# Four graphs per core through four attention and graph layers: a fixed list of 605 steps in another order

## The chip, the cores and the metric

One Trainium2 chip, all 8 cores. Every core runs the same program on its own 4 of the 32 graphs and never speaks to another core. The metric is the device time of the slowest core in microseconds, median over runs.

## The reference

Four layers in a row, over 32 graphs of 256 nodes with 256 features (x) and a sparse 256 x 256 adjacency (adj, 0 or 1, diagonal set). All float32. With its setup code left out:

```python
# layer 0: pre-norm attention with 8 heads of 32, bias from the adjacency, then an MLP
nx = ln(x, ln1);  q, k, v = nx @ wq + bq, nx @ wk + bk, nx @ wv + bv
attn = softmax(q @ k.T / sqrt(32) + where(adj > 0, 0.1 * adj * adj, -inf))
x1 = x + (attn @ v) @ wo + bo
x = x1 + gelu(ln(x1, ln2) @ w1 + b1) @ w2 + b2          # 256 -> 1024 -> 256
# layer 1: 8 heads, post-norm
q, k, v = x @ Wq + bq, x @ Wk + bk, x @ Wv + bv
x = ln(x + (softmax(where(adj == 0, -inf, q @ k.T / sqrt(32))) @ v) @ Wo + bo)
# layer 2: one head of 256, post-norm, no biases on q, k, v
x = ln(x + (softmax(where(adj == 0, -inf, (x @ Wq) @ (x @ Wk).T / 16)) @ (x @ Wv)) @ Wo + bo)
# layer 3: mean over the neighbours of each of 4 edge labels, then a gated update
agg = concat([(adj == d) / (sum(adj == d) + eps) @ x for d in 1..4])
out = relu(agg @ Wd.T + bd)
r = sigmoid(out @ Wri.T + bri + x @ Wrh.T + brh);  z = sigmoid(out @ Wzi.T + bzi + x @ Wzh.T + bzh)
n = tanh(out @ Wni.T + bni + r * (x @ Wnh.T + bnh))
return ln((1 - z) * n + z * x)
```

## The kernel before, in words

A graph is one tile of 2 x 128 rows by 256 columns. A core works on two graphs at a time, slot 0 and slot 1, in two turns: graphs 0 and 1, then 2 and 3. The two slots run offset to each other, so that products of one slot lie beside the norms and softmaxes of the other, and slot 0 of the second turn begins while slot 1 of the first is still in its last layers.

Products are split into a high and a low part for precision: every operand is a high half (WH, tTh, hh) and a rest (WL, tTl, hl), and TensorE (PE) forms high x high, high x low and low x high (`products`, L1242, the lines L1245, L1247, L1252). The high parts are made by ScalarE (ACT) as it copies from PSUM or by GpSimd (POOL) with `split` and `high`, the low parts by VectorE (DVE) in steps whose names end in `_low`. All transposes run on PE against an identity.

The work is a list of 605 steps, STEPS (L78 to L183), each a tuple: a name, the slot, and what distinguishes it (the layer or weight, the head, the part). Every engine walks this one list (`walk`, L429) and, at each step in which it has a part, issues that part. So the list fixes the order on each of the five queues (PE, DVE, ACT, POOL, and SyncE, which issues every DMA), and nothing else does. An engine waits within a step on semaphores for what the step needs from the others; how often a step has been met (`Tally`, L197) gives the value to wait for. Nothing behind a waiting instruction on the same queue can pass it.

The steps that are spoken of below:

- Start (SyncE and DVE): `load_x`, `load_adj`, `load_cols` (bias columns, L487), `load_ln` (the first layer norm's rows, L491), `load_first` (q0, k0, v0), `load_second` (o0, the other rows, w1), `load_ring` (the first two weights of a two-slot ring). `gains` prepares bias columns on DVE (L900 to L909).
- A norm: `stats` (DVE, L989 to L996), then POOL raises to the power -0.5 (L604), `centre` (DVE, L1013) and `norm` (DVE, L1023), each in two halves; then `turn` transposes on PE (L1347), ACT copies the high part and `turn_low` (L1030) makes the low one.
- Attention with 8 heads: `qk`, `qk_low`, `v`, then `pair` i (PE, L1382) for heads 2i and 2i+1; `score` h adds the mask bias and takes the row maximum on DVE (L1051), then ACT exponentiates (L783); `turn_p` h transposes the probabilities on PE (L1395) into one PSUM bank, and ACT copies it out (L753) before the next `turn_p` may begin; `pv` multiplies four heads (L1412). `recip` and `recip_turn` bring the reciprocal row sums, `heads` scales, `proj` projects (its sum on DVE at L1096, or L1093 for vo2).
- Mask preparation: `prep_copy`, `prep_bias`, `prep_mask` on POOL, `prep_edge` (L960), `prep_zero` (L965), `keeps` and `count` on DVE.
- MLP: `up` (gelu on ACT, L803), `up_low`, `down`, `mlp_sum`. `fold2` multiplies pairs of layer 2's weights (L1329).
- Layer 2: `a2`, `score2`, `turn_p2`, `z2`, `z2_low` (L1146), `proj` vo2. Layer 3: `turn_adj`, `masks`, `wd`, `wd_low`, `agg`, `turn_out`, `relu`, `relu_low`, `gates_hid`, `gates_out`, `gates`, `cand`, `turn_back` (L1596), a last norm ("fin") and `store`.

The norms are named by where they stand: "in" (first norm of layer 0), "mid" (ahead of the MLP; its transposes are ("turn", s, "norm")), "l1", "l2" and "fin". The code that gives the list its meaning:

```python
        def walk(e, tally, ops):
            for step in STEPS:
                tally.enter(step)
                if step[0] in ops:
                    ops[step[0]](*step[1:])
```

## Time and profile before

| | |
|---|---|
| median of 3 runs | 384.13 us (383.67 to 385.95) |
| the profiled execution's own time | 383.91 us |
| its span on the slowest core (core 5) | 381.8 us |
| spans of the 8 cores | 374.1 to 381.8 us |
| mean granted TensorE clock of the cores | 0.935 to 0.971 |
| moved by DMA | 13.32 MB, 35 GB/s on average |

The profile is of one execution on all 8 cores, read on the slowest core. PE is the engine with the most busy time, but the load is spread: DVE is busy for two thirds, ACT for over half. A busy share over the whole span says little here, since layer follows layer with other limits; the views by time, and what each idle stretch of PE waited for, say more. The granted clock is the share of full speed at which PE was let run; it lies at one of two levels at any moment, so a mean between them is a mixture. DMA matters in the first 22 us, when most of the weights come in, and little afterwards.

### The profile page before, as it was taken

How to read it: one execution, taken by the hardware profiler on the slowest of the kernel's cores; microseconds unless marked ns; L12 is line 12 of the kernel's file. 1: busy time of each engine (PE TensorE's matmuls, PEld its weight loads, DVE VectorE, ACT ScalarE, POOL GpSimd, SP SyncE). 2: the span in 40 equal slices, each digit the busy share in tenths (PEclk: the TensorE clock that was granted, in tenths of full speed). 3: DMA queues.
4: the chain of work that ended last, by engine and by line, in shares of the span. 5: the costliest groups of instructions: out<-in, count | busy, mean ns of one | idle time of the engine just before them, and what ended most of it. 6: DMA issues, size and time to landing. Idle time of an engine off the chain costs nothing. (4 is left out here: it accounts for less than half of the span.)

```text
span 381.8 us, 7341 instructions; the slowest of 8 cores (374.1 to 381.8 us)
## 1 busy us (share of the span) xinstructions
PE 329.6 (86%) x2670; PEld 289.8 (76%) x2670; DVE 254.3 (67%) x768; ACT 208.2 (55%) x538; POOL 138.7 (36%) x164
## 2 busy tenths in 40 slices
...
DMA packets 7763, 13.32 MB, mean 35 GB/s; under 512 B 816, under 2 KB 3888, under 8 KB 7600
## 3 DMA queue, kind: packets, MB, share of 16 engines
...
q8 instruction: 21, 0.34, 0.3%
...
## 5 line engine op out<-in xcount | busy, mean ns | idle before, releaser
L783 ACT ACTIVATE S<-S,nmax 128x256 f32<-128x256 f32 x128 | 63.6, 499 | 14.4 <-DVE nmax L1051 13.9
L604 POOL TENSOR_TENSOR rstd<-rstd,power 128x2 f32<-128x2 f32 x20 | 16.2, 808 | 137.3 <-DVE rstd L996 137.3
L1051 DVE CUSTOM_DVE_ANT_0 S<-bank,nb 128x256 f32<-128x256 f32 x128 | 47.6, 419 | 12.2 <-PE bank L1382 12.0
L1245 PE MATMUL bank<-tTh,WH 128*128 128x256 f32 x176 | 50.8, 315 | 3.6 <-DVE WL L915 3.1
L1395 PE MATMUL bank<-ident,S 128*128 128x128 f32 x256 | 42.2, 286 | 8.4 <-ACT PT L753 6.3
L753 ACT ACTIVATE PT<-bank 128x512 f32<-128x512 f32 x64 | 37.7, 589 | 20.6 <-PE bank L1395 18.6
L1247 PE MATMUL bank<-tTh,WL 128*128 128x256 f32 x176 | 48.4, 302 | 0.0
L1245 PEld LDWEIGHTS bank<-tTh,WH 128*128 128x128 f32 x176 | 36.9, 210 | 7.1 <-issue 5.1
L1395 PEld LDWEIGHTS bank<-ident,S 128*128 128x128 f32 x256 | 29.2, 143 | 16.8 <-ACT PT L753 9.9
L1247 PEld LDWEIGHTS bank<-tTh,WL 128*128 128x128 f32 x176 | 37.0, 210 | 0.0
L1245 PE MATMUL bank<-WH,tTh 128*128 128x256 f32 x120 | 32.6, 303 | 2.1 <-ACT tTh L753 1.9
L661 POOL TENSOR_SCALAR hh<-hf 128x512 fp32r<-128x512 f32 x19 | 12.2, 641 | 54.8 <-ACT hf L803 25.4
L1247 PE MATMUL bank<-WL,tTh 128*128 128x256 f32 x120 | 30.8, 288 | 0.0
L1252 PE MATMUL bank<-tTl,WH 128*128 128x256 f32 x176 | 30.2, 296 | 0.0
L1100 DVE TENSOR_TENSOR hl<-hf,hh 128x512 fp32r<-128x512 f32 x19 | 15.4, 816 | 18.8 <-POOL hh L661 18.8
L1245 PEld LDWEIGHTS bank<-WH,tTh 128*128 128x128 f32 x120 | 23.3, 194 | 4.9 <-issue 2.1
L1252 PEld LDWEIGHTS bank<-tTl,WH 128*128 128x128 f32 x176 | 26.3, 205 | 0.0
L1382 PE MATMUL bank<-kh,qh 32*128 32x256 f32 x128 | 22.1, 341 | 4.5 <-DVE kl L1039 3.1
L1347 PE MATMUL bank<-ident,nx 128*128 128x128 f32 x64 | 14.0, 328 | 12.0 <-DVE nx L1023 11.9
L598 POOL TENSOR_TENSOR WL<-rc,WH 128x512 fp32r<-128x512 f32 x18 | 23.8, 1320 | 1.5
L783 ACT ACTIVATION_READ_ACCUMULATOR S<-S,nmax 128x1 f32 x128 | 24.2, 189 | 0.0
L1247 PEld LDWEIGHTS bank<-WL,tTh 128*128 128x128 f32 x120 | 23.5, 196 | 0.0
...
## 6 DMA issues: line engine op xcount, KB each, us to landing
rc<-weights SPq DMA_DIRECT2D x22, 256.0 KB, 2.7
...
adjb<-adj SPq DMA_DIRECT2D x4, 256.0 KB, 2.9
xin<-x SPq DMA_DIRECT2D x4, 256.0 KB, 4.1
out<-res_y SPq DMA_DIRECT2D x4, 256.0 KB, 2.2
S<-weights SPq DMA_DIRECT2D x3, 256.0 KB, 7.7
...
```

The lines of the kernel that those rows point to most:

```text
L598: e.tensor_tensor(lo, part, f32(hi), ALU.subtract).then_inc(split_lo, 1)
L604: e.tensor_tensor(rstd[:, s, :], rstd[:, s, :], power[:, :], ALU.pow).then_inc(rstd_ok, 1)
L753: e.activation(dst, src, ACT.Copy).then_inc(done, 1)
L783: e.activation(S[:, h % SLOTS, r, :], S[:, h % SLOTS, r, :], ACT.Exp, bias=nmax[:, h % SLOTS, r:r + 1], scale=-1.0, accum_out=rsum[:, r, h ...
L1051: e.tensor_tensor_reduce(S[:, h % SLOTS, r, :], halved(h % 2)[:, r, :], nbias[s][a][:, r, :], 1.0, 3.3e38, ALU.add, ALU.min, nmax[:, h % S ...
L1100: tt(half_lo(t)[:, slot, :], half_f(t)[:, slot, :], f32(half_hi(t)[:, slot, :]), ALU.subtract).then_inc(done, 1)
L1245: e.matmul(dst, lh, rh, start=first and n == 0, stop=False, skip_group_check=True)
L1247: e.matmul(dst, *other, start=False, stop=False, skip_group_check=True)
L1252: ins = e.matmul(dst, *low, start=False, stop=last and n == len(terms) - 1, skip_group_check=True)
L1347: ins = e.transpose(halved(bk(t, 4))[:, c, r * P:r * P + P], rows[:, s, r, c * P:c * P + P], ident[:, :])
L1382: ins = e.matmul(halved(one % 2)[:, r, :], left[p:p + HD, s, c, r * P:r * P + P], right[p:p + HD, s, c, :], start=n == 0, stop=n == 2)
L1395: ins = e.transpose(halved(2)[:, k, r * P:r * P + P], S[:, h % SLOTS, r, k * P:k * P + P], ident[:, :])
```

## The change

The 605 tuples of STEPS stand in another order. Each tuple is there as often as before, the code that carries a step out is the same, and no size, buffer or semaphore differs. The table has one line more, so that every line number behind it is one higher. Two lines of the diff, the beginning of the table:

```diff
-    ("first", "q0"), ("first", "k0"), ("load_adj", 0, 0), ("load_cols",), ("prep_copy", 0), ("load_x", 0, 0),
+    ("load_x", 0, 0), ("load_first", "k0"), ("load_ln",), ("stats", 0, "in"), ("load_cols",), ("gains",),
```

What this does to the queues is seen at three places.

SyncE, the beginning of its queue: each row is a DMA, or several alike in a row. Before (adjb: adjacency of a slot, colv: bias columns, xin: x of a slot, rowv 128x512: the first layer norm's rows, S: q0, k0 and v0, PT: o0, rowv 128x3072: all other rows, hf and res_y: w1):

```order
1 L541 DMA adjb<-adj 128x2x256
2 L487 DMA colv<-cols 128x34
3 L550 DMA xin<-x 128x2x256
4 L491 DMA rowv<-rows 128x512
5 L483 DMA S<-weights 128x512 x3
6 L550 DMA xin<-x 128x2x256
7 L483 DMA PT<-weights 128x512
8 L500 DMA rowv<-rows 128x3072
9 L502 DMA hf<-weights 128x1024
10 L502 DMA res_y<-weights 128x1024
11 L541 DMA adjb<-adj 128x2x256
```

and now (rc: the ring):

```order
1 L551 DMA xin<-x 128x2x256
2 L484 DMA S<-weights 128x512
3 L492 DMA rowv<-rows 128x512
4 L488 DMA colv<-cols 128x34
5 L542 DMA adjb<-adj 128x2x256
6 L484 DMA S<-weights 128x512
7 L542 DMA adjb<-adj 128x2x256
8 L551 DMA xin<-x 128x2x256
9 L484 DMA S<-weights 128x512
10 L514 DMA rc<-weights 128x512 x2
```

The columns moved from second to fourth, the adjacency of slot 0 from first to fifth, k0 from among the three weights to second; q0 is now sixth, and the second slot's adjacency and x come ahead of o0, the other rows and w1.

DVE in the first turn, where slot 1 ends layer 1 (norm "l1") while slot 0 of the second turn is in its first attention. L1051 is a half of `score`. Before:

```order
273 L1096 TENSOR_TENSOR res_y<-bank,res_y 128x512
274 L989 BN_STATS st<-res_y 128x6 x2
275 L993 BN_AGGR mv<-st 128x2 x2
276 L996 TENSOR_SCALAR rstd<-mv 128x2
277 L1013 SCALAR_TENSOR_TENSOR nx<-res_y,mv,rowv 128x256 x2
278 L1023 SCALAR_TENSOR_TENSOR nx<-nx,rstd,rowv 128x256 x2
```

and now:

```order
265 L1097 TENSOR_TENSOR res_y<-bank,res_y 128x512
266 L1052 ISA S,nmax<-bank,nb 128x256
267 L1052 ISA nmax 128x1
268 L1052 ISA S,nmax<-bank,nb 128x256
269 L1052 ISA nmax 128x1
270 L990 BN_STATS st<-res_y 128x6 x2
271 L994 BN_AGGR mv<-st 128x2 x2
272 L997 TENSOR_SCALAR rstd<-mv 128x2
273 L1052 ISA S,nmax<-bank,nb 128x256
274 L1052 ISA nmax 128x1
275 L1052 ISA S,nmax<-bank,nb 128x256
276 L1052 ISA nmax 128x1
```

The sum, statistics, `centre` and `norm` stood together before; now a whole `score` stands between the sum and the statistics and another between these and `centre`, and the row behind the last one shown, ahead of `norm`, is a `score` again.

DVE in the second turn, where slot 1 ends layer 1 and slot 0 is in layer 2 (L1146 is slot 0's `z2_low`, L1093 its `proj` vo2). Before:

```order
515 L1140 RECIPROCAL rec<-rsum 128x2
516 L1146 TENSOR_TENSOR tTl<-bank,tTh 128x512
517 L1096 TENSOR_TENSOR res_y<-bank,res_y 128x512
518 L989 BN_STATS st<-res_y 128x6 x2
519 L993 BN_AGGR mv<-st 128x2 x2
520 L996 TENSOR_SCALAR rstd<-mv 128x2
521 L1013 SCALAR_TENSOR_TENSOR nx<-res_y,mv,rowv 128x256 x2
522 L1023 SCALAR_TENSOR_TENSOR nx<-nx,rstd,rowv 128x256 x2
523 L1093 SCALAR_TENSOR_TENSOR res_y<-bank,rec,res_y 128x256 x2
```

and now:

```order
511 L1141 RECIPROCAL rec<-rsum 128x2
512 L1097 TENSOR_TENSOR res_y<-bank,res_y 128x512
513 L990 BN_STATS st<-res_y 128x6 x2
514 L994 BN_AGGR mv<-st 128x2 x2
515 L997 TENSOR_SCALAR rstd<-mv 128x2
516 L1147 TENSOR_TENSOR tTl<-bank,tTh 128x512
517 L1014 SCALAR_TENSOR_TENSOR nx<-res_y,mv,rowv 128x256 x2
518 L1094 SCALAR_TENSOR_TENSOR res_y<-bank,rec,res_y 128x256 x2
519 L1024 SCALAR_TENSOR_TENSOR nx<-nx,rstd,rowv 128x256 x2
```

`z2_low` moved from ahead of the sum to behind the statistics, and the sum of vo2 from behind `norm` to ahead of it.

Elsewhere, told in words: score 2 of slot 0 stands behind `norm` of slot 1's first norm, and score 4 of the other slot within both "mid" norms of the first turn (between `centre` and `norm` of slot 0, between statistics and `centre` of slot 1); in the second turn `masks` of slot 1 stand behind slot 0's `relu_low`; in slot 1's first MLP the exponential of score 5 stands between the gelus of `up` 2 and `up` 3; `norm` of the second turn's slot 0 and a `recip` stand ahead of the first `agg`.

## Rows read from the trace of the kernel before

**Rows 1.** Cores view: span of each core, mean granted TensorE clock.

```profile
core 5: 381.8 us, clock 0.938
...
core 7: 374.1 us, clock 0.971
```

**Rows 2.** Page, part 1: busy us (share of the span) and instructions.

```profile
PE 329.6 (86%) x2670; PEld 289.8 (76%) x2670; DVE 254.3 (67%) x768; ACT 208.2 (55%) x538; POOL 138.7 (36%) x164
```

**Rows 3.** Waits of PE: line, whom it waits for, us in total, times, longest.

```profile
PE bank L1347 <- DVE nx L1023: 11.9, 10, 3.5
PE bank L1395 <- ACT PT L753: 6.3, 9, 1.0
PE bank L1596 <- DVE res_y L1218: 4.1, 1, 4.1
```

**Rows 4.** DMA issues of the first 40 us: count, KB each, us to landing.

```profile
rowv<-rows SPq DMA_DIRECT2D x1, 256.0 KB, 5.9
```

**Rows 5.** Timeline, 0 to 10 us: start, us, engine, line, operation [idle before, releaser].

```profile
2.18 0.46 SPq L491 DMA_DIRECT2D rowv<-rows  x1
...
3.97 0.34 DVE L900 TENSOR_TENSOR halves<-colv 128x2 f32<-128x2 f32 x1 [3.97 <-DMA colv<-cols]
...
4.70 0.48 DVE L909 TENSOR_SCALAR PT<-ones,colv 128x128 f32<-128x128 f32 x2
...
8.36 0.88 DVE L1013 SCALAR_TENSOR_TENSOR nx<-xin,mv,rowv 128x256 f32<-128x256 f32 x2
```

**Rows 6.** Page, part 5: busy us, mean ns of one | idle before, releaser.

```profile
L1051 DVE CUSTOM_DVE_ANT_0 S<-bank,nb 128x256 f32<-128x256 f32 x128 | 47.6, 419 | 12.2 <-PE bank L1382 12.0
```

**Rows 7.** Timeline, 22 to 44 us, VectorE and PE.

```profile
27.23 1.91 DVE L1023 SCALAR_TENSOR_TENSOR nx<-nx,rstd,rowv 128x256 f32<-128x256 f32 x2
...
38.29 1.07 PE L1412 MATMUL bank<-PT,V 128*32 128x256 f32 x16 [0.98 <-ACT PT L753]
38.89 0.42 DVE L965 TENSOR_SCALAR nb<-adjb 128x512 f32<-128x512 f32 x1
```

**Rows 8.** Timeline, 72 to 96 us, PE.

```profile
74.77 0.66 PE L1395 MATMUL bank<-ident,S 128*128 128x128 f32 x4 [0.74 <-ACT PT L753]
...
89.71 1.97 PE L1329 MATMUL bank<-rc 128*128 128x256 f32 x8 [1.04 <-DMA rc<-weights]
...
92.95 0.66 PE L1347 MATMUL bank<-ident,nx 128*128 128x128 f32 x4
```

**Rows 9.** Timeline, 174 to 184 us; last, the windows view: length, busy of engines, PEclk.

```profile
175.91 0.69 DVE L1096 TENSOR_TENSOR res_y<-bank,res_y 128x512 f32<-128x512 f32 x1 [1.07 <-issue]
...
178.90 0.88 DVE L1023 SCALAR_TENSOR_TENSOR nx<-nx,rstd,rowv 128x256 f32<-128x256 f32 x2 [0.20 <-POOL rstd L604]
...
180.75 0.60 PE L1347 MATMUL bank<-ident,nx 128*128 128x128 f32 x4
...
170.00:182.00 12.00, 10.38 (x69) 9.32 (x67) 8.14 (x27) 5.94 (x18) 4.85 (x5) 0.72 0.10 24
```

**Rows 10.** Timeline, 314 to 322 us, VectorE and PE.

```profile
316.16 0.69 DVE L1146 TENSOR_TENSOR tTl<-bank,tTh 128x512 fp32r<-128x512 f32 x1 [0.30 <-ACT tTh L753]
...
320.01 0.88 DVE L1023 SCALAR_TENSOR_TENSOR nx<-nx,rstd,rowv 128x256 f32<-128x256 f32 x2 [0.20 <-POOL rstd L604]
320.55 1.12 PE L1347 MATMUL bank<-ident,nx 128*128 128x128 f32 x4 [2.21 <-DVE nx L1023]
```

**Rows 11.** Timeline, 144 to 150 us, POOL.

```profile
146.40 0.79 POOL L592 TENSOR_SCALAR rc<-rc 128x512 f32<-128x512 f32 x1
...
148.01 1.29 POOL L598 TENSOR_TENSOR WL<-rc,WH 128x512 fp32r<-128x512 f32 x1
```

**Rows 12.** Timeline, 345 to 350 us, PE.

```profile
347.86 0.74 PE L1252 MATMUL bank<-hl,WH 128*128 128x256 f32 x4 [1.09 <-DVE hl L1100]
```

**Rows 13.** Timeline, 93 to 98 us, ACT.

```profile
94.74 1.28 ACT L803 ACT_TABLE_LOAD   x1
96.04 0.84 ACT L803 ACTIVATE hf<-bank,colv 128x256 f32<-128x256 f32 x2
```

More of the change, by code:

```diff
@@ new lines @@
+    ("load_x", 1, 0), ("prep_copy", 1), ("qk_low", 0, 0), ("first_low", "v0"), ("first", "v0"), ("second",),
+    ("pair", 0, 0, 0), ("load_first", "v0"), ("score", 0, 0, 0), ("load_ring",), ("score", 0, 0, 1), ("v", 0, 0),
+    ("prep_edge", 1), ("stats", 1, "in"), ("load_second",), ("pair", 0, 0, 1), ("split", "w1", 3), ("centre", 1, "in"),
+    ("prep_zero", 0), ("turn_p", 0, 0, 0), ("norm", 1, "in"), ("split", "w1", 2), ("turn_p", 0, 0, 1),
+    ("split", "w2", 1), ("score", 0, 0, 2), ("turn", 1, "in"), ("score", 0, 0, 3), ("prep_bias", 1), ("pair", 0, 0, 2),
@@ new lines @@
+    ("qk_low", 0, 1), ("pair", 0, 1, 0), ("score", 0, 1, 1), ("score", 0, 1, 0), ("pv", 1, 0, 7), ("heads", 1, 0),
+    ("heads_low", 1, 0), ("fold2", 0), ("pair", 0, 1, 1), ("score", 0, 1, 2), ("turn_p", 0, 1, 0), ("score", 0, 1, 3),
+    ("proj", 1, "o0"), ("stats", 1, "mid"), ("pair", 0, 1, 2), ("score", 0, 1, 4), ("centre", 1, "mid"),
+    ("norm", 1, "mid"), ("turn_p", 0, 1, 3), ("fold2", 1), ("turn", 1, "norm"), ("turn_p", 0, 1, 1),
+    ("turn_low", 1, "norm"), ("up", 1, 0), ("turn_p", 0, 1, 2), ("up", 1, 1), ("up", 1, 2), ("down", 1, 0),
@@ new lines @@
+    ("turn_p2", 1), ("turn_p", 0, 0, 2), ("score", 0, 0, 5), ("score", 0, 0, 4), ("z2", 1), ("residual", 1, "l1"),
+    ("load_adj", 1, 1), ("z2_low", 1), ("turn_p", 0, 0, 3), ("masks", 1), ("proj", 1, "vo2"), ("pair", 0, 0, 3),
+    ("stats", 1, "l2"), ("pv", 0, 0, 3), ("turn_p", 0, 0, 5), ("centre", 1, "l2"), ("score", 0, 0, 7),
+    ("turn_p", 0, 0, 4), ("norm", 1, "l2"), ("turn", 1, "l2"), ("prep_zero", 0), ("prep_copy", 1),
+    ("turn_low", 1, "l2"), ("wd", 1, 0), ("wd", 1, 1), ("stats", 1, "in"), ("prep_edge", 1), ("turn_p", 0, 0, 7),
```

189 lines of the change are left out of this document (89 added, 100 removed), and 3 rows, old and new, of the table STEPS.

## The prediction

> **What bounds the kernel now.** The profiled execution took 383.9 us, and its slowest core's span is 381.8 [rows 1], so 2.1 us lie around the span. The median of the runs shown is 384.13, 0.2 above, so what I add to the span moves the median by as much. I first read the busy time of the engines: TensorE (PE) 329.6 us or 86%, VectorE (DVE) 254.3, ScalarE (ACT) 208.2, GpSimd (POOL) 138.7 [rows 2]. The change removes no work, so PE's own 330 us stay. What an order can move is the rest of the span, 52 us in which PE waits, and the pace at which PE runs while it is busy. Then I read who PE waits for: transposes at L1347 wait 11.9 us in ten places for the normalised rows (nx, L1023), head transposes at L1395 6.3 us for the ACT copy that frees their PSUM bank, and the last transpose 4.1 us for the end of the gates [rows 3]. So the waits stand where a chain runs PE, DVE, POOL, DVE, PE: `proj`, sum, statistics, power, `norm`, `turn`. What such a place costs is the length of DVE's queue from `proj` to `norm`, less the PE work put in between.
>
> Last the cores: core 7 needs 374.1 us at a mean granted clock of 0.971, core 5 381.8 at 0.938 [rows 1]. They run one program, so the 7.7 us are stretches in which PE had the lower of its two levels (1.2 instead of 2.4 GHz).
>
> **The change, part by part.** All 605 steps stay; I price the places where a queue that PE waits for is changed.
>
> *Start, +0.7.* SyncE now issues x, k0, the layer norm rows and only then the columns; before, the columns were second. `gains`, which needs them, ran at 3.97 us in an idle DVE, and `centre` at 8.36 [rows 5]. Before, the layer norm rows stood behind about as many bytes (0.5 MB of adjacency and x) as they do now (x and k0), and landed 5.9 us after an issue at 2.18 [rows 4, 5], at 8.1. So the columns come at about 8.2, `gains` runs then, and it stands ahead of `centre`: eight operations that took 1.21 us (3.97 to the end of the last, 4.70 + 0.48) [rows 5]. `centre` starts near 9.4 instead of 8.4, +1.0. The later stages give some back: `first_low v0` leaves the place ahead of `count`, but comes back behind `qk_low`. I take +0.7; bounds 0 (q0, now the sixth transfer, decides as before) and +1.6 (nothing returned).
>
> *Scores 2 and 3 of slot 0, +0.4.* `norm` of slot 1 took 1.91 us here [rows 7]; score 2 stood ahead of it and now stands behind, together with a `prep_edge` and a `prep_zero` (0.42 us, [rows 7], the other has its shape) that came in ahead of it. `pair` 2 needs score 3, so it comes some 0.8 to 1.1 later. Against that `pair` 3 now stands between `turn_p` 3 and `pv`, which waited 0.98 us for the copy [rows 7]: that wait goes. `keeps` now stands ahead of `qk_low`, and the later probabilities hold the next head transposes by part of it. Net +0.4, bounds -0.6 and +1.3.
>
> *Slot 0's `mid` norm, +0.6.* score 4 now stands between `centre` and `norm`. A score is two halves of 0.42 us [rows 6]; as neighbours overlap I take 0.75, of which `norm`'s wait for POOL's power (0.2 us, as in [rows 9]) hides some.
>
> *A head transpose at 74.8, -0.5.* It waited 0.74 us for the copy of the one before [rows 8]; two transposes of other kinds now lie between. -0.5, bounds -0.7 and 0.
>
> *Slot 1's `mid` norm, +0.7.* Before, PE had `turn_p`, `fold2`, `turn_p` and `pair` between `proj` and `turn`, and also waited 1.04 us for a transfer inside, so that `turn` followed at 92.95 without a wait [rows 8]. Now score 4 stands in DVE's chain (+0.75), and one `turn_p` less (0.66, [rows 8]) covers it, while the transfer's wait is swallowed: 0.75 + 0.66 less what lay idle, 1.04 at most. Between 0.4 and 1.4; I take 0.7.
>
> *`agg` of slot 0, +0.5.* `norm` of the next input and `recip` move ahead of the first `agg` on DVE, and POOL does `split nh` ahead of the power that this `norm` needs: 146.40 to 148.01 + 1.29 = 149.30, 2.9 us [rows 11]. If POOL is there in time nothing happens; if not, up to 2 us. +0.5.
>
> *Slot 1's `l1` norm, +1.4, the largest.* Before, DVE went from the sum (175.91) through statistics and `centre` straight to `norm` (178.90), 2.99 us [rows 9]. Now scores 1, 3 and 2 stand inside that chain: 3 x 0.75 = 2.25. `pair` 1 also waits for score 1, which stands behind the sum, so PE cannot run ahead. But PE ran this stretch at a granted clock of 0.72 and came to the transposes at 180.75, 1.4 after the first half of `norm` (178.90 + 0.44) [rows 9]. That slack takes part of the 2.25: 0.85 is left on this core; without it 2.25. Behind it `turn_low` now stands after statistics and `centre` of the final norm (the same four operations took 2.1 here, from 175.91 + 0.69 = 176.60 to 178.70, 0.2 ahead of `norm`, [rows 9]), and `a2`'s last products wait for it about 0.6. Together +1.4, bounds 0.6 and 2.8.
>
> *`up` in the second turn, +0.6.* Both scores 4 and 5 now stand ahead of the final `centre` that `up` 0 waits for; before only one did: 0.75 less what PE's own delay hides, 0.6; bounds 0 and 0.75.
>
> *`z2_low` in the tail, +1.1.* It ran at 316.16, ahead of slot 1's sum, in time that DVE had spare; now it stands behind slot 1's statistics, and slot 0's `vo2` sum, two halves like those of `norm` (0.88), ahead of slot 1's `norm` [rows 10]. `norm` at 320.01 so moves by 0.69 + 0.88 = 1.6; PE's 2.21 us wait at 320.55 grows by that, less a `turn_adj` that now fills it (0.4 to 0.5 at full clock). Bounds 0.5 and 1.6.
>
> *`masks` behind `relu_low`, -1.1.* At 347.86 the gates' last products waited 1.09 us for `relu_low`, which stood behind `masks` [rows 12]. That wait goes whole.
>
> *Small ones, -0.6.* Statistics of the last norm now come ahead of `relu_low` and let POOL begin the last gates about 0.3 earlier; in slot 0's `l1`/`l2` stretch a few short waits close, -0.3; both are chosen from the order alone, bounds 0 and -1.
>
> *At nothing:* one more pair of table loads. In slot 1's `up` the exponential of score 5 now stands between `up` 2 and `up` 3, so ACT switches tables twice more, 1.28 us each, the next operation 0.02 behind it [rows 13]: 2.56 us, hidden under the `down`, `pair` and `pv` products that PE runs there, which need no exponential of scores 6 and 7 yet. Without that cover it costs 2.6.
>
> Sum: 0.7 + 0.4 + 0.6 - 0.5 + 0.7 + 0.5 + 1.4 + 0.6 + 1.1 - 1.1 - 0.6 = +3.8. Span 385.6, with 2.1 around it 387.7 us.
>
> **Rivals.** *Nothing comes of it (384).* The lengthened chains lie where PE has slack from its low clock on the cores that end last, as at 170 to 182, and slot 1's `l1` and `mid` norms (1.4 and 0.7) with the start (0.7) fall to nothing: 387.7 - 2.8 = 384.9, or 384 with the low ends of the others. For it: the 1.4 us of slack. Against: cores at full clock have none.
>
> *Faster (379).* The waits of PE for the bank copy, 6.3 us in nine places [rows 3], go in most places, as they do at `pv` and at 74.8. At four fifths of them gone, 5 us: 384 - 5 = 379. It decides at the copies: where another product stands between two head transposes the wait goes. Against: new pairs of neighbouring head transposes appear, as behind slot 0's last `down` in the second turn.
>
> *The clock (391).* More or longer waits near 90 and 175 leave PE at 1.2 GHz in one or two more stretches. Core 5 against core 7 shows 7.7 us between few and many; a third to a half of that is +3: 391. The same mechanism can save where waits go.
>
> *The table loads show (390).* ACT holds back the probabilities and `turn_p` copies of slot 1's `mid` stretch by the 2.6 us: 390.3. The Trainium skill (ScalarE: Activation LUTs, What ACT_TABLE_LOAD costs) counts a drain beside each load, 2.66 us for a switch; by that the extra pair would be 5.3 us and the total about 393 at worst, an estimate. The trace shows no drain: operations follow within 0.02 us.
>
> **Chances.** Forecast (385.5 to 390) 0.44; nothing comes of it 0.22; faster 0.20; clock 0.09; table loads 0.05. The likeliest gives 387.7. To leave out no more than 2 in 10 the range takes in half of the faster case, down to 379.5, and the clock's up to 393. Within about 1% (3.8 us, what a measurement of this kernel can tell from no change) lie 380.3 to 388.0: half of the forecast and the case of nothing, with a little of the faster one, 0.45. Slower by over 1%: the other half of the forecast, clock and tables, 0.36. Faster by over 1%: 0.19.
>
> **What would show it.** In the changed profile, PE's waits for nx at L1347 (one line further down) should rise from 11.9 us, with one of 1 us or more before slot 1's `l1` transposes near 180; the wait of the gates' last products for `relu_low` should be gone; that for the bank copies should fall below 6.3; `gains` should start near 8 us; two more table loads should be there without PE waiting for them. I am wrong if the nx waits fall, if the granted clock of the slowest core moves by more than 0.01, or if DVE reaches the `l1` `norm` no later after its sum than 3 us.

## The result, and the profile after

| | before | after |
|---|---|---|
| median of 4 runs each | 384.94 us (383.67 to 385.95) | 395.65 us (395.24 to 396.89) |
| ratio, 95% interval | | 1.0301 [1.0253, 1.035] |
| span of the slowest core in the profiled execution | 381.8 us | 393.1 us |
| mean clock of the 8 cores, their mean span | 0.947, 378.6 us | 0.939, 389.3 us |

The new order is slower by 10.7 us. I forecast 3.8: the sign was right, the size was not, and the time lies above my range (379.5 to 393). In some executions of the kernels below, the cores of a die ran at a mean clock of 0.77 to 0.89; a kernel that had few others has no ratio in the table further down, and the ratios of p1, p2 and t2 hold such executions.

The slowest core is now core 0. From the view of the cores, which answers to [rows 1]:

```profile
core 0: 393.1 us, clock 0.921
...
core 3: 388.0 us, clock 0.946
```

Part 1 of the page (busy time, share of the span, instructions), which answers to [rows 2]:

```profile
PE 336.3 (86%) x2670; PEld 293.8 (75%) x2670; DVE 260.9 (66%) x768; ACT 211.1 (54%) x540; POOL 138.6 (35%) x164
```

Two engines are busy for longer although no instruction was added but a pair of table loads: PE by 6.7 us (core 0 against core 5), DVE by 6.6. What PE waits for on core 0 (total, times, longest), answering to [rows 3]:

```profile
PE bank L1348 <- DVE nx L1024: 16.4, 18, 5.2
PE bank L1396 <- ACT PT L754: 5.6, 9, 1.1
PE bank L1597 <- DVE res_y L1219: 3.9, 1, 3.9
...
PE bank L1383 <- DVE nmax L1052: 2.2, 4, 0.9
PE bank L1253 <- DVE tTl L1147: 2.0, 1, 2.0
```

The wait for normalised rows is up from 11.9 to 16.4 us, and in eighteen places instead of ten. That for the bank copies fell from 6.3 to 5.6. Why the rows come late is seen in the groups of DVE and ACT with their shapes kept apart (count, busy, mean ns of one, idle before). Before and then after:

```profile
L1023 DVE SCALAR_TENSOR_TENSOR nx<-nx,rstd,rowv 128x256 f32<-128x256 f32 x32 | 18.2, 610 | 2.0 <-POOL rstd L604 2.0
L1013 DVE SCALAR_TENSOR_TENSOR nx<-res_y,mv,rowv 128x256 f32<-128x256 f32 x24 | 10.6, 480 | 0.0
```

```profile
L1024 DVE SCALAR_TENSOR_TENSOR nx<-nx,rstd,rowv 128x256 f32<-128x256 f32 x32 | 23.2, 764 | 1.1 <-POOL rstd L605 1.0
L1014 DVE SCALAR_TENSOR_TENSOR nx<-res_y,mv,rowv 128x256 f32<-128x256 f32 x24 | 12.1, 546 | 0.1
L804 ACT ACT_TABLE_LOAD x6 | 7.7, 1283 | 0.1
L784 ACT ACT_TABLE_LOAD x6 | 7.7, 1283 | 0.1
```

The same 32 halves of `norm` take 764 ns each instead of 610, 5.0 us more on the slowest core, and 24 of `centre` 546 instead of 480. I had added durations of DVE as if an order couldn't change them.

Over all cores, PE's idle time (from the start of the span to PE's last row, less the time that its rows cover, mean of the 8 cores) is 46.0 us before and 53.3 after, +7.3; its busy time 326.7 and 330.1, +3.4. Together they are the 10.7. By stretch of the program, where PE's idle time moved most (T2: the second turn):

| stretch on PE, up to | idle before | idle after | length |
|---|---|---|---|
| slot 0's `qk` of T2 (holds slot 0's `agg`) | 2.5 | 3.7 | +3.0 |
| slot 1's `a2` (holds its `l1` norm) | 2.0 | 4.8 | +3.1 |
| T2, slot 0's MLP sum | 1.1 | 2.8 | +2.3 |
| T2, slot 0's `proj` vo2 (holds its `l1` norm and `z2_low`) | 2.5 | 5.7 | +4.1 |
| the end (gates) | 5.4 | 4.3 | -1.1 |
| the eight others | 32.5 | 32.1 | -0.7 |

And the norms whose length on DVE moved most (both halves, mean of the cores, us; the texts put ahead of the runs count 0.08 us more for each):

| | before | after | POOL beside it, after |
|---|---|---|---|
| slot 0 `mid` | 2.24 | 1.28 | less than before |
| slot 0 `l2` | 0.88 | 1.47 | `prep_copy` |
| slot 1 `l1`, `centre` | 0.87 | 2.05 | `cand` |
| T2 slot 0 `in` | 0.87 | 1.62 | a `split` |
| T2 slot 0 `mid` | 0.87 | 1.81 | the residual of `mid` |
| T2 slot 1 `mid` | 0.88 | 1.34 | the residual of `mid` |
| T2 slot 0 `l1` | 0.88 | 1.81 | slot 1's residual of x2 |
| T2 slot 1 `l2` | 0.88 | 2.28 | slot 0's first gates |

Here is one as it runs, T2 slot 0 `l1`, from the timeline of core 0 (start, duration, engine; in brackets what the engine waited for):

```profile
313.06 1.60 POOL L657 TENSOR_TENSOR res_y<-res_y,rowv 128x256 f32<-128x256 f32 x2
313.12 1.81 DVE L1024 SCALAR_TENSOR_TENSOR nx<-nx,rstd,rowv 128x256 f32<-128x256 f32 x2 [0.20 <-POOL rstd L605]
314.12 0.44 PE L1348 MATMUL bank<-ident,nx 128*128 128x128 f32 x2 [0.31 <-DVE nx L1024]
314.99 0.44 PE L1348 MATMUL bank<-ident,nx 128*128 128x128 f32 x2 [0.43 <-DVE nx L1024]
```

POOL starts a residual 0.06 us ahead of `norm`; `norm` then needs 1.81 us where 0.88 is its time alone [rows 9], and both pairs of transposes wait for its halves. A row like this fits what the Trainium skill (SBUF — State Buffer, Who interferes with whom) says: a DVE instruction with two inputs in SBUF contends with a GpSimd instruction that reads SBUF, and the later of the two to issue is held. `norm` and `centre` have two such inputs. The trace agrees that the two contend: 1.81 against 0.88 us. It does not show the loss on the later one alone: at 149.12 below, `norm` starts 0.11 us ahead of a `split`, and still takes 1.91 us, while the `split` takes 1.51 us, and 1.29 in r3 where no `norm` stands beside it.

The timeline of core 3 at four places to which I come back: `agg` of slot 0, slot 1's `l1`, T2 slot 0's `mid`, and the tail, with `gains` in front:

```profile
7.21 0.16 DVE L901 TENSOR_TENSOR halves<-colv 128x2 f32<-128x2 f32 x1 [1.82 <-DMA colv<-cols]
...
149.12 1.91 DVE L1024 SCALAR_TENSOR_TENSOR nx<-nx,rstd,rowv 128x256 f32<-128x256 f32 x2
149.23 1.51 POOL L599 TENSOR_TENSOR WL<-rc,WH 128x512 fp32r<-128x512 f32 x1
150.94 0.24 DVE L1059 RECIPROCAL rec<-rsum 128x16 f32<-128x16 f32 x1
151.83 0.66 PE L1425 MATMUL bank<-ident,nx 128*128 128x128 f32 x4 [1.02 <-DVE nx L1062]
...
175.12 0.69 DVE L1097 TENSOR_TENSOR res_y<-bank,res_y 128x512 f32<-128x512 f32 x1 [0.77 <-issue]
176.54 0.38 PE L1383 MATMUL bank<-kh,qh 32*128 32x256 f32 x2 [0.92 <-DVE nmax L1052]
177.76 0.71 POOL L605 TENSOR_TENSOR rstd<-rstd,power 128x2 f32<-128x2 f32 x1 [6.48 <-DVE rstd L997]
178.28 1.91 DVE L1014 SCALAR_TENSOR_TENSOR nx<-res_y,mv,rowv 128x256 f32<-128x256 f32 x2
178.44 1.47 POOL L702 TENSOR_TENSOR res_y<-res_y,hf 128x512 f32<-128x512 f32 x1
179.98 1.33 POOL L705 TENSOR_TENSOR res_y<-res_y 128x512 f32<-128x512 f32 x1
180.80 1.19 DVE L1024 SCALAR_TENSOR_TENSOR nx<-nx,rstd,rowv 128x256 f32<-128x256 f32 x2
181.37 0.66 PE L1597 MATMUL bank<-ident,res_y 128*128 128x128 f32 x4 [1.81 <-POOL res_y L705]
181.86 0.62 PE L1348 MATMUL bank<-ident,nx 128*128 128x128 f32 x4
...
234.85 1.59 POOL L657 TENSOR_TENSOR res_y<-res_y,rowv 128x256 f32<-128x256 f32 x2
234.91 1.81 DVE L1024 SCALAR_TENSOR_TENSOR nx<-nx,rstd,rowv 128x256 f32<-128x256 f32 x2 [0.20 <-POOL rstd L605]
...
324.30 0.68 DVE L1147 TENSOR_TENSOR tTl<-bank,tTh 128x512 fp32r<-128x512 f32 x1
325.04 0.74 PE L1253 MATMUL bank<-WH,tTl 128*128 128x256 f32 x4 [1.98 <-DVE tTl L1147]
```

### The profile page after: what moved, and what is told of

Read it like the earlier page. It is cut to its first block, busy times and chain, and to the rows that moved or that the text cites. A ratio compares the mean times of both kernels' runs of the same rounds, so it can differ in the third digit from the quotient of the medians.

```text
span 393.1 us, 7346 instructions; the slowest of 8 cores (387.5 to 393.1 us)
## 1 busy us (share of the span) xinstructions
PE 336.3 (86%) x2670; PEld 293.8 (75%) x2670; DVE 260.9 (66%) x768; ACT 211.1 (54%) x540; POOL 138.6 (35%) x164
## 4 chain that ended last, share of the span: by engine, by line
PE 40%; issue 13%; DVE 9%; POOL 6%; ACT 5%; DMA 2%; POOLq 0%; DVEq 0%
PE bank L1246 10%; PE bank L1248 9%; PE bank L1253 9%; PE bank L1547 4%; DVE nx L1024 2%; PE bank L1383 2%; POOL WL L599 2%; DMA rc<-weights 2%; PE bank L1348 2%; POOL res_y L657 1%; PE bank L1396 1%; DVE S L1052 1%; POOL rstd L605 1%; ACT S L784 1%; ACT tTh L754 1%
## 5 line engine op out<-in xcount | busy, mean ns | idle before, releaser
L1396 PE MATMUL bank<-ident,S 128*128 128x128 f32 x256 | 43.8, 294 | 7.5 <-ACT PT L754 5.6
L1248 PE MATMUL bank<-tTh,WL 128*128 128x256 f32 x176 | 47.9, 299 | 0.0
L1396 PEld LDWEIGHTS bank<-ident,S 128*128 128x128 f32 x256 | 30.2, 148 | 17.2 <-ACT PT L754 8.8
L1248 PE MATMUL bank<-WL,tTh 128*128 128x256 f32 x120 | 31.6, 293 | 0.0
L1348 PE MATMUL bank<-ident,nx 128*128 128x128 f32 x64 | 14.6, 334 | 16.4 <-DVE nx L1024 16.4
L1383 PE MATMUL bank<-kh,qh 32*128 32x256 f32 x128 | 22.3, 344 | 5.4 <-DVE kl L1040 3.0
L1348 PEld LDWEIGHTS bank<-ident,nx 128*128 128x128 f32 x64 | 7.7, 159 | 22.7 <-DVE nx L1024 22.5
```

The lines of the kernel that those rows point to most:

```text
L1248: e.matmul(dst, *other, start=False, stop=False, skip_group_check=True)
L1348: ins = e.transpose(halved(bk(t, 4))[:, c, r * P:r * P + P], rows[:, s, r, c * P:c * P + P], ident[:, :])
L1383: ins = e.matmul(halved(one % 2)[:, r, :], left[p:p + HD, s, c, r * P:r * P + P], right[p:p + HD, s, c, :], start=n == 0, stop=n == 2)
L1396: ins = e.transpose(halved(2)[:, k, r * P:r * P + P], S[:, h % SLOTS, r, k * P:k * P + P], ident[:, :])
```

## The experiments

The theory (BESIDE): most of the loss comes from POOL's elementwise steps, which now stand beside `norm` or `centre` in chains that PE waits for, and from steps of POOL that PE waits for themselves (`cand`). The rival (QUEUE): it comes from DVE's own queue, the scores and sums that stand between a sum and its `norm`, as I forecast. Every kernel is one of the two orders with a few steps moved by one helper, `put(a, i, b, j)`: the i-th occurrence of step a goes to right behind the j-th of step b (second occurrences are those of the second turn).

```diff
+def put(a, i, b, j):
+    s = [n for n, x in enumerate(STEPS) if x == a][i - 1]
+    STEPS[s] = None
+    STEPS.insert([n for n, x in enumerate(STEPS) if x == b][j - 1] + 1, a)
+    STEPS.remove(None)
```

Two measures stand beside the times: PE's idle time as above, from the profiled execution, and a span at one clock. For the second, the cores of all runs of a kernel that have a mean clock of 0.905 or more give a straight line of span against clock (about 2 us per 0.01), and the line is read at 0.94; it is the span of a middling core, not of the slowest. Where a kernel has no ratio, or one with a wide interval, these two are what I go by. The times are medians over all executions.

| kernel | time, us | ratio to before | PE idle | span at 0.94 |
|---|---|---|---|---|
| before | 384 to 385 | | 46.0 | 379.2 |
| after | 395.65 | 1.0301 [1.0253, 1.035] | 53.3 | 389.1 |
| p1_pool_away | 401.9 | 1.0388 [1.0302, 1.0473] | 52.3 | 389.7 |
| b1_pool_beside | 390.29 | 1.0217 [1.0127, 1.0308] | 47.9 | 382.4 |
| l1_scores | 407.2 | | 53.4 | 389.8 |
| l2_cand | 396.36 | 1.0309 [1.0236, 1.0382] | 51.5 | 387.3 |
| p2_pool_gated | 398.91 | 1.0318 [1.0224, 1.0411] | 51.4 | 387.9 |
| t2_tail | 401.4 | 1.0405 [1.0336, 1.0474] | 51.7 | 388.3 |
| a1_norm | 402.4 | | 49.7 | 387.6 |
| m1_masks | 382.61 | 0.9945 [0.9911, 0.9979] | 45.0 | 378.5 |
| l3_both | 402.2 | | 51.2 | 387.9 |
| l4_turn | 392.8 | 1.0188 [1.0104, 1.0272] | 52.7 | 388.5 |
| l5_score1 | 395.32 | 1.0277 [1.0227, 1.0327] | 51.6 | 387.7 |
| s1_start | 395.29 | 1.0258 [1.019, 1.0326] | 52.5 | 389.7 |
| r1_repair | 395.01 | 1.0111 [1.0064, 1.0159] | 49.2 | 383.4 |
| r4_repair | 390.0 | 1.0107 [1.0063, 1.0151] | 48.0 | 383.7 |
| r5_repair | 389.22 | 1.0117 [1.007, 1.0163] | 47.3 | 383.1 |
| r2_best | 382.95 | 0.9978 [0.9947, 1.0009] | 45.1 | 379.2 |
| r3_best | 381.36 | 0.988 [0.983, 0.993] | 44.1 | 377.5 |

The intervals of most single moves overlap that of after, so what one move is worth is read from its stretch and the last two columns. Read at one clock, the new order costs 9.9 us (379.2 to 389.1).

### POOL beside the norms

p1_pool_away takes four POOL steps of the second turn away from norms in the new order; b1_pool_beside puts the same four beside norms in the old one.

```diff
 # p1_pool_away, on the new order
+put(("residual",0,"mid"), 2, ("turn_low",0,"norm"), 2); put(("residual",1,"mid"), 2, ("turn_low",1,"norm"), 2)
+put(("residual",1,"x2"), 2, ("turn_low",0,"l1"), 2); put(("prep_copy",0), 2, ("turn_low",0,"l2"), 1)
 # b1_pool_beside, on the old order
+put(("residual",0,"mid"), 2, ("stats",0,"mid"), 2); put(("residual",1,"mid"), 2, ("centre",1,"mid"), 2)
+put(("residual",1,"x2"), 2, ("centre",0,"l1"), 2); put(("prep_copy",0), 2, ("centre",0,"l2"), 1)
```

> The changed kernel with four steps of POOL alone put later (second turn: residual 0 mid, residual 1 mid, residual 1 x2, prep_copy 0), each behind the transposes of the norm beside which it ran; no other queue changes. Theory BESIDE (a VectorE norm takes longer while POOL works next to it): the norms of slot 0 mid, slot 1 mid, slot 0 l1 and slot 0 l2, now 1.88, 1.42, 1.89 and 1.55 us in the mean of the cores, return to about 0.96 each; PE's waits for them fall by 2 to 3 us and the time comes to about 393. Theory QUEUE (only the length of VectorE's queue ahead of a norm matters, as I predicted): nothing, 395.7.

> The kernel before with the same four POOL steps put where the changed kernel has them, right behind the statistics or the centre of the norm; nothing else moved. BESIDE: those four norms rise from 0.96 to between 1.4 and 1.9 us, and 2 to 3 us are added to 384.9: about 387.5. QUEUE: unchanged, 384.9.

In b1 the residual of x2 and `norm` repeat the pattern of after, on an order that is the old one everywhere else. Timeline of core 3 of b1, then of core 3 of p1, T2 slot 0 `l1` in both:

```profile
303.16 1.59 POOL L656 TENSOR_TENSOR res_y<-res_y,rowv 128x256 f32<-128x256 f32 x2
303.23 1.81 DVE L1023 SCALAR_TENSOR_TENSOR nx<-nx,rstd,rowv 128x256 f32<-128x256 f32 x2 [0.20 <-POOL rstd L604]
304.23 0.44 PE L1347 MATMUL bank<-ident,nx 128*128 128x128 f32 x2 [0.31 <-DVE nx L1023]
```

```profile
309.41 0.88 DVE L1024 SCALAR_TENSOR_TENSOR nx<-nx,rstd,rowv 128x256 f32<-128x256 f32 x2 [0.19 <-POOL rstd L605]
309.95 0.83 PE L1348 MATMUL bank<-ident,nx 128*128 128x128 f32 x4
```

Four POOL steps, moved with nothing else, make the old kernel's time 1.0217 [1.0127, 1.0308] of what it was, and 3.2 us longer at equal clock (382.4 against 379.2). The four norms take 1.34, 1.35, 1.81 and 1.20 us in place of 0.87 to 0.88, so BESIDE is right in kind and a little high in size (it had 1.4 to 1.9, less 0.08). In p1 the same `norm` is back at 0.88 and PE's transposes wait for nothing; the stretch up to slot 0's `proj` vo2 loses 1.4 us of idle time (5.7 to 4.3). But p1 as a whole gained nothing at equal clock. T2 slot 0's `in` norm grew from 1.62 to 2.05 us, and the two residuals of `mid` were moved in the list past steps in which POOL waits for nothing, so on POOL's own queue they stayed where they were, and `norm` of slot 0 still took 1.80 us (core 3, at 236.54). p2_pool_gated puts them behind steps for which POOL does wait.

```diff
+put(("residual",0,"mid"), 2, ("stats",1,"fin"), 1); put(("residual",1,"mid"), 2, ("up",1,0), 2)
```

> The changed kernel with two POOL steps of the second turn held back by a POOL step that waits: residual 0 mid behind the power of slot 1's last norm, residual 1 mid behind slot 1's up 0; no other queue changes. (The earlier try had moved them in the list, but nothing stood between on POOL, so they ran beside the norms as before.) BESIDE: the norms of slot 0 mid and slot 1 mid fall from 1.88 and 1.42 us to about 0.96, PE's waits before their transposes (0.99 and 1.98 in the mean of the cores) by 1.2 to 1.4 together; time lower by as much, or more if the stretch at lower clock behind the first of them goes too. QUEUE: nothing.

Timeline of core 3 of p2, T2 slot 0 `mid`:

```profile
234.82 0.88 DVE L1024 SCALAR_TENSOR_TENSOR nx<-nx,rstd,rowv 128x256 f32<-128x256 f32 x2 [0.20 <-POOL rstd L605]
...
239.61 1.42 POOL L657 TENSOR_TENSOR res_y<-res_y,rowv 128x256 f32<-128x256 f32 x2
```

The residual now runs at 239.61, not at 234.85, and `norm` takes 0.88 instead of 1.81. PE's wait ahead of the transposes falls from 0.99 to 0.10 us in the mean of the cores. At slot 1's `mid`, `norm` is back at 0.88 too, but its transposes still wait 1.44 us of 1.98. Idle time of slot 0's stretch up to the MLP sum: 2.8 to 2.0; its length 24.2 to 22.3, almost the 21.9 of before.

### Slot 1's `l1` norm, my largest term

l1_scores moves scores 3 and 2 out of the chain; l2_cand moves `cand` of slot 0 to where POOL has time, l3_both does both; l4_turn puts the scores still later; l5_score1 leaves them in the chain and puts score 1 ahead of the sum.

```diff
 # l1_scores
+put(("score",0,0,3), 2, ("norm",1,"l1"), 1); put(("score",0,0,2), 2, ("score",0,0,3), 2)
 # l2_cand
+put(("cand",0), 1, ("prep_mask",0), 2)
 # l4_turn: l2_cand and
+put(("score",0,0,3), 2, ("turn",1,"l1"), 1); put(("score",0,0,2), 2, ("score",0,0,3), 2)
 # l5_score1: l2_cand and
+put(("score",0,0,1), 2, ("score",0,0,0), 2)
```

> The changed kernel with scores 3 and 2 of slot 0 put behind slot 1's norm l1 in the first turn, so that VectorE has 1.36 us less between the sum and the norm. QUEUE: the transposes at about 183 us come 1.4 us or more earlier, time about 394.2. Theory MIX (PE's transpose of the gated update, L1597, stands ahead of those of the norm and waits for POOL's cand, which stands behind the power of l1 on POOL): the norm is ready earlier but PE still waits for cand until the same moment, nothing gained, 395.7.

> The changed kernel with slot 0's cand put ahead of the scores and of slot 1's l1 statistics in the first turn, as the kernel before has it; the scores stay in VectorE's chain. MIX: the wait of L1597 for POOL (1.8 us on several cores) goes, and slot 1's l1 centre, now 2.13 us in the mean of the cores beside cand, returns to 0.96, so 1.0 to 1.5 us are gained: about 394.4. QUEUE: the norm comes no earlier, 395.7.

> The changed kernel with both moves at slot 1's first norm l1: cand put early and scores 3 and 2 put behind the norm. QUEUE, once cand is out of the way: 1.4 us less than with cand alone moved (which took PE's waits in this stretch from 4.8 to 3.4 us in the mean of the cores): waits of about 2.0. If the scores in the chain cost nothing there because PE waits for score 3 elsewhere: 3.4 as with cand alone.

Idle time of PE in the stretch up to slot 1's `a2`: before 2.0, after 4.8, l1_scores 5.7, l2_cand 3.4, l3_both 4.6, l4_turn 4.1, l5_score1 2.8. Taking the scores out of the chain never helped; in l1_scores it is `norm` that runs beside `cand`, and takes 2.90 us (1.11 in after), while `centre` is back at 0.87. Moving `cand` did help. Timeline of core 3 of l2_cand:

```profile
175.69 1.29 POOL L705 TENSOR_TENSOR res_y<-res_y 128x512 f32<-128x512 f32 x1
178.05 0.39 PE L1383 MATMUL bank<-kh,qh 32*128 32x256 f32 x2 [0.95 <-DVE nmax L1052]
179.79 0.88 DVE L1014 SCALAR_TENSOR_TENSOR nx<-res_y,mv,rowv 128x256 f32<-128x256 f32 x2
180.91 0.60 PE L1597 MATMUL bank<-ident,res_y 128*128 128x128 f32 x4
```

In after, `cand` (L702, L705) ran at 178.44 to 181.3, beside `centre`, and PE's `turn_back` (L1597), which stands ahead of the norm's transposes, waited 1.81 us for it. In l2 it is done before the sum's statistics, `centre` takes 0.88 and `turn_back` doesn't wait. What is left is the other wait, of `pair` 1 for score 1 (0.95), which l5 removes. In l3 the later scores cost something new: ACT's part of a step moves with it, and the copy for `a2` stood behind two exponentials (PE waited 1.86 us on core 1).

> The changed kernel with cand early and scores 3 and 2 put behind slot 1's first turn l1, so that ScalarE copies the transposes ahead of their exponentials (with the scores directly behind the norm, that copy came behind two exponentials and a2 waited 1.86 us for it). QUEUE: what the scores in VectorE's chain cost beside cand shows now: PE's waits between qk and a2, 3.4 us with cand alone moved, fall to 2.2 or lower (the kernel before has 2.0). If the place is bound by score 1 and cand alone: 3.3 to 3.4.

> The changed kernel with cand early and score 1 of slot 0 put ahead of the sum of slot 1's l1 projection, right behind score 0; scores 3 and 2 stay in the norm's chain. Theory SCORE1 (pair 1 waits for score 1, which stands behind the sum): the wait of 0.9 us ahead of pair 1 goes, PE's waits from qk to a2 fall from 3.4 us with cand alone to about 2.5, so that cand and score 1 together make up the 2.8 that this stretch gained. QUEUE (scores 3 and 2): 3.4 stays, or the sum comes later by the 0.7 of score 1 and with it the norm.

Timeline of core 3 of l5_score1: `pair` 1 has no wait, and the norm's transposes 0.72 us:

```profile
176.10 0.38 PE L1383 MATMUL bank<-kh,qh 32*128 32x256 f32 x2
...
180.27 0.83 PE L1348 MATMUL bank<-ident,nx 128*128 128x128 f32 x4 [0.72 <-DVE nx L1024]
```

The scores left in the chain show once `cand` is away: in the mean of the cores the norm's transposes wait 0.25 us in l2 and 0.59 in l5, against 0.33 before. In l4, without them, that wait is gone, but they now stand ahead of `turn_low` on DVE, and `a2` waits for it, 1.37 us instead of 0.36. Timeline of core 1 of l4_turn:

```profile
183.85 0.73 PE L1253 MATMUL bank<-tTl,WH 128*128 128x256 f32 x4 [1.19 <-DVE tTl L1031]
```

So of QUEUE's 1.5 us for scores 2 and 3, part of the 2.25 that I counted, some 0.3 are seen at the norm, and no place tried for them was cheaper. Score 1 costs 0.9, through `pair` 1 and not through `norm`; without it the stretch is 0.6 us less idle (3.4 to 2.8), though l5 reads no better than l2 at equal clock. l4's better ratio than l2's isn't borne out by its stretch or its idle time, so I don't build on it.

### The tail, `agg`, the masks, the start

```diff
 # t2_tail, on the new order
+put(("z2_low",0), 2, ("z2",0), 2); put(("norm",1,"l1"), 2, ("centre",1,"l1"), 2)
 # a1_norm, on the new order
+put(("norm",0,"in"), 2, ("agg",0,3), 1)
 # m1_masks, on the old order
+put(("masks",1), 2, ("relu_low",0), 2)
 # s1_start, on the new order
+put(("load_cols",), 1, ("load_x",0,0), 1)
```

> The changed kernel with z2_low of slot 0 put back behind z2 and slot 1's norm l1 ahead of slot 0's vo2 sum, in the second turn, as the kernel before has them. QUEUE as I priced it: 1.1 us gained. From the trace of the changed kernel (proj vo2 waits 1.98 for z2_low, less 1.40 that the transposes wait less): 1.9 to 2.0 us gained, the stretch from the l1 projection to score2 back from 12.2 to 10.2 us on an undisturbed core.

Idle time up to slot 0's `proj` vo2 falls from 5.7 to 3.1, and rises behind it from 1.5 to 2.8: 1.3 us net. In the mean of the cores the wait of 1.98 us for `z2_low` goes, and the one of slot 1's `l1` transposes grows from 0.81 to 1.64.

> The changed kernel with the first norm of slot 0's second graph put back behind the last agg, as the kernel before has it; recip stays where it is. QUEUE: recip comes 1.8 us earlier on VectorE, the transposes of the reciprocals (L1425) no longer wait 1.27 us, and agg's own chain is 1.8 shorter: 1.3 us gained, against the +0.5 I had given to this place. If agg were bound by something else there (ScalarE's copies of wd, at one per 1.4 us): nothing beyond the wait of L1425, and part of it comes back at the next agg: 0 to 0.5.

The stretch with `agg` is 33.5 us long after and 31.8 here, its idle time 3.7 and 2.2. In after, `norm` stood ahead of `recip` and beside a `split` (1.91 at 149.12), so `recip` behind it ran at 150.94 and PE waited 1.02 for it at 151.83. Timeline of core 5 of a1_norm:

```profile
149.16 0.24 DVE L1059 RECIPROCAL rec<-rsum 128x16 f32<-128x16 f32 x1
150.72 0.60 PE L1425 MATMUL bank<-ident,nx 128*128 128x128 f32 x4
156.66 0.87 DVE L1024 SCALAR_TENSOR_TENSOR nx<-nx,rstd,rowv 128x256 f32<-128x256 f32 x2
```

> The kernel before with one move of the changed one: masks of slot 1 behind relu_low of slot 0 in the second turn. As I priced it: the wait of 1.09 us of the gates' products for relu_low goes whole, 1.1 to 1.2 us gained, 383.0. If another wait took its place (the masks come later for slot 1's first agg): nothing.

One step, alone in the old order: 0.9945 [0.9911, 0.9979]; the last stretch is 47.9 us long instead of 49.0. PE's wait in the gates' products falls from 1.27 to 0.58 us in the mean of the cores; in after it is gone.

> The changed kernel with the load of the bias columns second in SyncE's queue again, right behind x. As I priced the start: the preparation of the bias columns runs before the statistics or between them, not between statistics and centre, and the first centre starts near 7.2 instead of 8.2 us: 1.0 us earlier there, and 0.7 us off the whole. If the norm rows, now one place later, decide: nothing, or up to 0.5 lost.

The idle time up to the first MLP sum is 16.7 after and 16.6 with the columns in their old place: no gain. Timeline of core 3 of s1_start:

```profile
7.59 0.88 DVE L1014 SCALAR_TENSOR_TENSOR nx<-xin,mv,rowv 128x256 f32<-128x256 f32 x2 [1.74 <-DMA rowv<-rows]
```

`centre` comes 0.57 us earlier (7.59 against 8.16) but now waits 1.74 us for the rows, and what PE gets by it is gone before the MLP.

### Together

r1_repair joins the residual of x2, p2, l2, l1, t2 and a1; r4_repair has the scores as in l4, r5_repair as in l5.

> The changed kernel with all repairs together: residual 1 x2 behind residual 0 l1, the two residuals of mid held back on POOL, cand early, scores 3 and 2 behind the norm l1, z2_low and slot 1's second norm l1 as before, the norm of slot 0's second graph behind agg. If each place stands for itself, the gains of the single moves add: PE's waits fall by 1.4 (x2), 1.1 (mid), 1.4 (cand), 1.3 (z2_low) and 1.5 (agg), 6.7 together, and the median comes to 395.7 - 7 to 8, about 388; with the scores up to 1.4 more, 387. If the order as a whole were slower for another reason (its stretches at the lower clock): 392 or more.

> All repairs as before, but scores 3 and 2 behind slot 1's first turn l1 instead of its norm. QUEUE: the stretch from qk to a2, whose waits were 4.5 us with all repairs, falls to about 2.2; the median comes 2 us lower than the first version of all repairs, whose ratio to the kernel before was 1.011: about 1.006, 386.5. If the scores cost nothing there: 1.008 to 1.011.

> All repairs, with score 1 ahead of the sum and scores 3 and 2 left in the chain. By SCORE1 PE's waits fall from 53.4 us of the changed kernel to 53.4 - 1.4 (x2) - 0.8 (mid) - 1.4 (cand) - 0.9 (score 1) - 1.3 (z2_low) - 1.5 (agg) = 46.1, those of the kernel before, and the ratio to it is 1.005 or less, with what stays put down to the lower clock of the beginning. If the other repairs do not add: 48 to 49 and 1.010.

r5 brings the ratio from 1.0301 to 1.0117 [1.007, 1.0163], 0.0184 of 385 or 7.1 us; at equal clock 6.0 us, PE's idle time from 53.3 to 47.3. It misses what it was put at, 1.005 and 46.1. The single moves make 5.3 at equal clock: 1.2 (p2), 1.8 (l2), 0.8 (t2) and 1.5 (a1); the residual of x2 was not moved by itself. These eight moves leave the order after otherwise as it was. r1, r4 and r5 lie within 0.6 us at equal clock, so the place of the scores decides little. BESIDE thus stands for the largest part shown, about 4.4 of the 9.9 us (p2, l2, and the 1.4 of idle time that p1 took from the stretch of x2), and not for most of the loss; 2.3 are DVE's queue in the tail and at `agg`, there with a `norm` that a `split` had lengthened.

What does not come back is PE's busy time. The profiles in which every core has a clock of 0.92 or more show it best in groups: before, b1, m1, r2 and r3 have 326.1 to 327.8 us of it; after, l2, l4, l5 and s1 330.0 to 331.6; r1 and r5 328.3 and 329.7. Time at the lower clock, by the stretches that are granted it: 35.9 and 41.6 us in the mean of the first two groups, 40.4 and 42.1 in r1 and r5. A product of L1245 takes 135 ns at the full clock and 254 at the lower in the kernel before, but PE isn't busy all of that time: from core to core within these profiles, busy time grows by 0.33 us for each us at the lower clock. The 5.7 us between the first two groups so make an estimated 1.9 us, half of the 3.7 by which their busy time differs; the other half isn't explained. In single profiles it moves by several us (m1, which is faster than before, shows 39.7 where before shows 34.4), so no one move can be priced by it.

### A version that beats both

With BESIDE in hand the old order has a place to mend: slot 0's `l1` `norm` of the first turn took 1.89 us there, beside `split` ri.

```diff
 # r3_best, on the old order
+put(("masks",1), 2, ("relu_low",0), 2); put(("split","ri",0), 1, ("residual",0,"l1"), 1)
 # r2_best: r3_best's and
+put(("split","w2",3), 1, ("up",0,0), 1); put(("split","k1",0), 1, ("up",0,1), 1)
+put(("residual",0,"mid"), 1, ("up",0,3), 1); put(("turn_p",1,0,5), 1, ("qk",0,1), 1)
```

> A version of the kernel before meant to beat both: masks of slot 1 behind relu_low of slot 0 (1.1 us by the run with it alone), and by BESIDE the POOL steps next to two norms of the first turn put elsewhere: split ri behind residual 0 l1, split w2 3, split k1 and residual 0 mid behind slot 0's ups, where POOL waits; turn_p 5 of slot 1 behind qk. BESIDE: the norms of slot 0 mid and l1, 2.31 and 1.97 us in the mean of the cores, come near 0.96, and PE's waits for them (1.07 and 1.96) fall by 1.0 each: 384.1 - 1.1 - 2.0 - 0.4, about 380.5. QUEUE: only masks and turn_p, 382.6.

> The kernel before with masks of slot 1 behind relu_low of slot 0, and split ri behind residual 0 l1 on POOL, without the moves of split w2 3 and split k1 that pushed the ups' high halves late. BESIDE: slot 0's norm l1 from 1.97 to 0.96 us in the mean of the cores, PE's waits from turn 1 sum to proj vo2 from 5.0 to 4.1 us as in the version with more moves; with the 1.1 of masks 2.0 together, 382. QUEUE: masks alone, 382.9.

r3 takes 381.36 us, 0.988 [0.983, 0.993] of before. Timeline of core 3 of r3: the `split` runs behind `norm`, which takes 0.88:

```profile
122.79 0.88 DVE L1023 SCALAR_TENSOR_TENSOR nx<-nx,rstd,rowv 128x256 f32<-128x256 f32 x2 [0.20 <-POOL rstd L604]
...
125.83 1.29 POOL L598 TENSOR_TENSOR WL<-rc,WH 128x512 fp32r<-128x512 f32 x1
```

r2 shortens `norm` 0 `mid` too (2.24 to 0.88 us) and loses it again: on POOL the splits of w2 and k1 now stand among slot 0's `up` steps, whose high halves come late, `down` 2 waits 2.23 us for them (nothing before, mean of the cores), and PE's idle time up to the first MLP sum grows from 16.4 to 17.3. Its time, 382.95 us, is what QUEUE had said (382.6) and not the 380.5 of BESIDE. A POOL step has to go somewhere, and what waits for it decides whether the place is better.

## Why the prediction was wrong, step by step

**"The change removes no work, so PE's own 330 us stay", and with it every duration of DVE.** This is the step that failed. The sum counted rows in DVE's queue and took the length of each from before. Orders change durations: `norm` from 610 to 764 ns and `centre` from 480 to 546 in their groups, by whether POOL works beside them, and PE's busy time went from 326.7 to 330.1. The rows were there to be read before: `norm` at 1.91 us in [rows 7], which I used as a size without asking why it wasn't 0.88. POOL's moved steps (the residuals of T2, `cand`, a `split`) were on no line of my sum; shown at their places they cost 1.4 us (x2, idle time of its stretch), 1.2 (the two of `mid`, at equal clock) and 1.8 (`cand`, at equal clock). b1 puts four such steps beside norms in the old order and costs 3.2 us at equal clock.

**Slot 1's `l1` norm, +1.4.** The stretch lost 2.8 us of PE, but not as put. DVE did come to `norm` late, 180.80 against a sum at 175.12, 5.7 us where 3 was the mark. But PE's waits there were for `cand` (1.34 us in the mean of the cores), which I had on no line, and for score 1 (0.87). They brought PE to the norm's transposes late: these waited for nothing at 181.86, and 0.17 us in the mean of the cores (0.33 before), where I had set 1 us or more as the sign. With `cand` and score 1 out of the way 0.59 is left (l5).

**`agg`, +0.5.** The place was right, the wait was not. I had said that nothing happens if POOL is in time with the power; it was, and `norm` started at 149.12, where I had 149.30. The loss, 1.5 by a1, came from DVE's queue behind it: `recip` waited for a `norm` that was stretched as well, and PE for `recip`.

**`z2_low`, +1.1.** 1.3 of idle time by t2, 0.8 at equal clock: the size is right by luck. I had the 2.21 us wait of slot 1's `l1` transposes grow; it fell to 0.81, and PE waited 1.98 us ahead of `proj` vo2 for `z2_low` itself. **`masks`, -1.1.** Right: m1 has it alone in the old order, 1.1 us of the last stretch.

**`up` in the second turn, +0.6.** The stretch up to slot 0's MLP sum lost 1.7 us of idle time; p2 shows that its residuals beside `norm` made about half of that (2.8 to 2.0), which the sum had left out. The wait that I had priced isn't there: `up` 0 waits 0.05 us in after and nothing before, in the mean of the cores.

**The first turn, +0.7 at the start, +0.4, +0.6, -0.5 and +0.7.** The first three lie in the stretch up to slot 0's MLP sum: +1.7 forecast, 0.3 of idle time and 0.7 of length measured. For the start s1 gives nothing back, so its lower bound of nothing is nearer (`gains` came at 7.21, near the 8 that I gave). At the scores `pair` 2 waited 0.59 more, and `pv`'s wait fell by 0.82, both as told; I had set the sum of the two at +0.4, and it is -0.2. Slot 0's `mid` `norm` became shorter (2.24 to 1.28): the same unpriced effect with the other sign, under which a score in its chain didn't show (its transposes wait 1.06 us, 1.07 before). The head transpose, -0.5, gave 0.74, its whole wait. Slot 1's `mid` transposes wait 0.32 more, where I had 0.7. None of these but the start was tried alone. **The small ones, -0.6,** weren't tried either, and no stretch of their own shows them.

**Table loads at nothing.** Six and six in place of five and five in the two groups [rows 13], and no wait of PE names them. The rival that priced them fell.

**The rivals.** *Faster* fell: the bank copies did give up 0.7 us, but not 5. *The clock* came in part, together with the waits and not in their stead: the mean clock fell from 0.947 to 0.939, some 1.7 us by the line of 2 us per 0.01, and 9.9 of the 10.7 us stay when all is read at one clock. I had made the two exclusive and gave the second 0.09, so the range ended at 393, below 384 + 7.3 + 3.4. The mark that I set for being wrong, a slowest core whose clock moves by more than 0.01, was reached: 0.938 to 0.921.

**Open.** Of the 9.9 us at equal clock, 6.0 are shown by moves that give them back, and 3.9 stay in r5: some 1.3 us of idle time, net of what the new order gains at the gates, and about 3 of busy time, the lower clock in part. The longest wait left that I had on no line is that of T2 slot 1's `mid` transposes: 1.98 us in after and 1.51 in r5, none before, when a `turn_p` ahead of them waited 1.29 instead (0.45 in r5). Timeline of core 5 of r5_repair:

```profile
267.87 0.83 PE L1348 MATMUL bank<-ident,nx 128*128 128x128 f32 x4 [1.51 <-DVE nx L1024]
```

What the rest hangs on isn't settled: the stretches with `agg` and behind slot 1's `a2` have 3.0 us each at the lower clock in r5 and 0.4 before, without more idle time. Slot 1's last `l2` norm (2.28 us beside gates) was left as it is in all of them.
